# Node stages of a four-layer graph network: centring, sums and residuals as matmuls, roots as exp and ln

### What is the reference?

```python
def _layernorm(x, eps=1e-05):
    m = mean(x); v = var(x)
    return (x - m) / sqrt(v + eps)
# layer 0: recurrent cell
messages = segment_sum(nodes[src] @ W_msg.T + b_msg, dst)
msg = messages + mean(nodes, axis=0)
r, z = sigmoid(i_r + h_r), sigmoid(i_z + h_z)   # i = msg @ w_ih.T + b_ih, h = nodes @ w_hh.T + b_hh
n = tanh(i_n + r * h_n)
out0 = layer_norm((1 - z) * n + z * nodes, gamma, beta) + messages
# layer 1: attention with 8 heads, gate, norm over the nodes, feed-forward
h = x + beta * x_r + (1 - beta) * out
hc = h - gn_ms * mean(h, axis=0)
h = hc / sqrt(mean(hc * hc, axis=0) + 1e-05) * gn_w + gn_b
out1 = h + gelu(h @ W1 + b1) @ W2 + b2
# layer 2: softmax aggregation, message norm
msg = agg / maximum(norm(agg), 1e-12)
out2 = (x + msg * norm(x)) @ mlp_w + mlp_b
# layer 3: two graph attention convolutions with 2 heads
x = _layernorm(x + out)          # after each layer
```

### What does the change do?

A norm becomes seven steps: a matmul with I - avg centres (and takes in the terms that were added before), the variance is a matmul with a full averaging matrix whose result already stands on all partitions, and the root and reciprocal are Ln and then Exp with scale -0.5, each over 128 x 3200. ffn2, mlp and gamma are multiplied with the centring matrix, and this and the other weight steps are done in group 3 of pass e0. Sums such as A + X + C are accumulated in PSUM by matmuls with the identity. In layer 0 the candidate product comes ahead of the turn, and b_msg times the degree is a one-row matmul. In layer 2 the squares, sums and roots of the node features stand behind pass e2 and no longer ahead of it, and the reciprocal of the denominator is Ln and Exp. Keys and values are made by one matmul per tile. The first four groups' marks (and edge rows in e2) are loaded before the table of the pass is saved. Nodes without edges read a blank row and are not masked. The diff, cut:

```diff
-    return [f"{p}.mean", f"{p}.center", f"{p}.square", f"{p}.var", f"{p}.std", f"{p}.inv", f"{p}.spread",
-            f"{p}.scale"]
+    return [f"{p}.{n}" for n in ("center", "centered", "square", "var", "log", "inv", "scale")]
...
+        def first_loads(sp, e, e_before):
+
+            sp.wait_ge(SEM[e_before, "num"], GROUPS)
+            if KINDS[e_before]["kind"] in ("attn", "gat"):
+                sp.wait_ge(SEM[e_before, "one_hot"], GROUPS)
+            if e == "e2":
+                turn(sp, "a.h")
+            for g in range(RING):
+                load_marks(sp, e, Group(g))
+                if e == "e2":
+                    load_ea(sp, Group(g))
...
+            pool.wait_ge(blank_rows, BLANK_ROWS)
+
+            for b, (lo, hi) in enumerate(PARTS):
+                tiles = slice(lo, hi)
+                if e != "e0":
+                    turn(pool, f"{e}.ends", b)
...
+        def weights_tensor(pe):
+
+            turn(pe, "p.turn")
+            for c in range(4):
+                pe.transpose(bank(2)[:, c * D:(c + 1) * D], w("ffn2", c * D, D), w("ident"))
+            pe.transpose(bank(3)[:, 0:D], w("mlp"), w("ident")).then_inc(whole_done, 1)
+            turn(pe, "p.fold")
+            for c in range(4):
+                pe.matmul(bank(2)[:, c * D:(c + 1) * D], clip[:, 0, c * D:(c + 1) * D], cen[:, :], start=True, stop=True)
+            pe.matmul(bank(3)[:, 0:D], clip[:, 1, 0:D], cen[:, :], start=True, stop=True).then_inc(whole_done, 1)
...
-        def norm_tensor(pe, p, x, c, q):
-            linear(pe, f"{p}.mean", [(w("avg"), x)])
-            node_sums(pe, f"{p}.var", q, w("avg", 0, 1))
-            spread_nodes(pe, f"{p}.spread", 1)
+        def norm_tensor(pe, p, terms_, q):
+            linear(pe, f"{p}.center", terms_)
+            linear(pe, f"{p}.var", [(w("avg"), q)])
...
-        def norm_vector(dve, p, x, c, out):
-
-
-            for b, n, _ in turns(dve, f"{p}.center"):
-                nc.vector.tensor_tensor(c[:, n], x[:, n], PN[:, n], ALU.subtract).then_inc(part_done[b], 1)
-            for b, _, tiles in turns(dve, f"{p}.inv"):
-                nc.vector.reciprocal(ns[:, 1, tiles], ns[:, 0, tiles]).then_inc(part_done[b], 1)
+        def norm_vector(dve, p, c, q, out, bias=None):
+
+            for b, n, _ in turns(dve, f"{p}.centered"):
+                if bias is None:
+                    op = nc.vector.tensor_copy(c[:, n], PN[:, n])
+                else:
+                    op = nc.vector.tensor_scalar(c[:, n], PN[:, n], bias, None, ALU.add)
+                op.then_inc(part_done[b], 1)
             for b, n, _ in turns(dve, f"{p}.scale"):
-                nc.vector.tensor_tensor(out[:, n], c[:, n], PN[:, n], ALU.mult).then_inc(part_done[b], 1)
+                nc.vector.tensor_tensor(out[:, n], c[:, n], q[:, n], ALU.mult).then_inc(part_done[b], 1)
...
+                    if not past(g, 4) and g == 3:
+                        weights_tensor(pe)
...
+            pe.wait_ge(SEM["e0", "evac"], GROUPS)
+            linear(pe, "hn", [(w("w_hh", 2 * D, D), X)])
             rows_to_features(pe, "e0.turn", R[:, :, 0:D])
-            linear(pe, "msg", [(w("w_msg"), A)])
+            pe.wait_ge(degrees_here, 32)
+            for b, c, _ in turns(pe, "msg"):
+                pe.matmul(PN[:, c], w("w_msg"), A[:, c], start=True, stop=False)
+                pe.matmul(PN[:, c], message_row[:, :], C[0:1, c], start=False, stop=True).then_inc(part_done[b], 1)
             linear(pe, "r", [(w("w_ih", 0, D), S1), (w("w_hh", 0, D), X)])
             linear(pe, "z", [(w("w_ih", D, D), S1), (w("w_hh", D, D), X)])
-            linear(pe, "hn", [(w("w_hh", 2 * D, D), X)])
-            linear(pe, "in", [(w("w_ih", 2 * D, D), S1)])
-            norm_tensor(pe, "ln0", B, S1, C)
-            norm_tensor(pe, "n0", A, S1, C)
+            linear(pe, "in", [(w("w_ih", 2 * D, D), S1), (w("ident"), A)])
+            norm_tensor(pe, "ln0", [(cen[:, :], B), (cen[:, :], A)], C)
+            norm_tensor(pe, "n0", [(cen[:, :], X), (cen[:, :], S1), (gamma_cen[:, :], B)], C)
...
+            for half in range(2):
+                for b, _, tiles in turns(pe, f"kv{half}"):
+                    mm = None
+                    for k, i in pairs_of(tiles, half):
+                        mm = pe.matmul(kv_bank(b, k), X[:, i * P:(i + 1) * P], w("wk", 0, 2 * D), start=True, stop=True)
+                    if mm is None:
+                        pe.sem_inc(part_done[b], 1)
+                    else:
+                        mm.then_inc(part_done[b], 1)
...
+            linear(pe, "a.h", [(w("ident"), A), (w("ident"), X), (w("ident"), C)])
             for c in range(4):
                 linear(pe, f"ffn{c}", [(w("ffn1", c * D, D), C)])
-            linear(pe, "ffn", [(w("ffn2", c * D, D), G4[c]) for c in range(4)])
-            norm_tensor(pe, "n1", A, S1, C)
+            norm_tensor(pe, "n1", [(w("ffn2", c * D, D), G4[c]) for c in range(4)] + [(cen[:, :], C), (cen[:, :], X)], C)
             features_to_rows(pe, "x2", X)
+            edges_tensor(pe, "e2")
             node_sums(pe, "c.nx", C, w("ones", 0, 1))
-            edges_tensor(pe, "e2")
-            rows_to_features(pe, "c.turn", R[:, :, 0:D])
-            node_sums(pe, "c.na", B, w("ones", 0, 1))
-            spread_nodes(pe, "c.spread", 4)
-            linear(pe, "c.mlp", [(w("mlp"), A)])
-            norm_tensor(pe, "n2", A, S1, C)
+            for b, c, tiles in turns(pe, "c.turn"):
+                for i in range(tiles.start, tiles.stop):
+                    o = PN[:, i * P:(i + 1) * P]
+                    pe.matmul(o, R[:, i, 0:D], w("ident"), start=True, stop=False, is_transpose=True)
+                    mm = pe.matmul(o, w("ident"), X[:, i * P:(i + 1) * P], start=False, stop=True)
+                mm.then_inc(part_done[b], 1)
+            norm_tensor(pe, "n2", [(w("mlp"), A), (cen[:, :], X)], C)
...
+            norm_tensor(pe, "n3", [(cen[:, :], A)], C)
...
             for b, c, _ in turns(dve, "msg_out"):
-                nc.vector.scalar_tensor_tensor(A[:, c], C[:, c], w("b_msg"), PN[:, c], ALU.mult, ALU.add).then_inc(
-                    part_done[b], 1)
-            for b, c, _ in turns(dve, "hn_out"):
-                nc.vector.scalar_tensor_tensor(B[:, c], PN[:, c], w("b_hh", 2, 1), B[:, c], ALU.add,
-                                               ALU.mult).then_inc(part_done[b], 1)
-            two("in_out", B, PN, B, ALU.add)
-            two("h1", S1, X, B, ALU.subtract)
-            two("h2", S1, S1, C, ALU.mult)
-            two("h3", B, S1, B, ALU.add)
-            norm_vector(dve, "ln0", B, S1, B)
-            two("y0b", A, A, B, ALU.add)
-            two("y0c", A, A, X, ALU.add)
-            norm_vector(dve, "n0", A, S1, X)
-            for b, c, tiles in turns(dve, "k_row"):
-                nc.vector.tensor_copy(R[:, tiles, 0:D], PN[:, c].rearrange("p (t d) -> p t d", d=D)).then_inc(
-                    part_done[b], 1)
-
+                nc.vector.tensor_copy(S1[:, c], PN[:, c]).then_inc(part_done[b], 1)
+            two("rh", A, A, B, ALU.mult)
+            two("d1", A, X, B, ALU.subtract)
+            two("d2", A, A, C, ALU.mult)
+            norm_vector(dve, "ln0", B, C, B)
+            norm_vector(dve, "n0", A, C, X, norm_bias[:, 0:1])
...
-            two("a.diff", C, A, B, ALU.subtract)
-            two("a.mix", C, C, S1, ALU.mult)
-            two("a.att", A, A, C, ALU.subtract)
-            two("a.h", A, A, X, ALU.add)
+            over_heads("a.norm", R, 1, HEADS1)
+
+            two("a.d1", C, B, A, ALU.subtract)
+            two("a.d2", C, C, S1, ALU.mult)
...
+       "c.log", "c.rden", "c.agg", "c.sq", "c.na", "c.roota", "c.max", "c.inv", "c.ratio", "c.live", "c.scaled",
+       "c.turn", "c.feat"]
     + norm_steps("n2")
...
-            for b, _, tiles in turns(dve, "c.better"):
-                nc.vector.tensor_tensor(A_rows[:, tiles, :], R[:, tiles, D:2 * D], S1_rows[:, tiles, :],
-                                        ALU.mult).then_inc(part_done[b], 1)
-            for b, _, tiles in turns(dve, "c.better2"):
-                nc.vector.scalar_tensor_tensor(A_rows[:, tiles, :], A_rows[:, tiles, :], 2.0, S1_rows[:, tiles, :],
-                                               ALU.subtract, ALU.mult).then_inc(part_done[b], 1)
-            for b, _, tiles in turns(dve, "c.norm"):
-                nc.vector.tensor_tensor(R[:, tiles, 0:D], R[:, tiles, 0:D], A_rows[:, tiles, :],
-                                        ALU.mult).then_inc(part_done[b], 1)
-            for b, _, tiles in turns(dve, "c.mask"):
-                nc.vector.scalar_tensor_tensor(R[:, tiles, 0:D], R[:, tiles, 0:D], 1e-7,
-                                               live_rows(tiles, D, minus_live), ALU.subtract, ALU.mult).then_inc(
-                    part_done[b], 1)
-
+            for b, _, tiles in turns(dve, "c.na"):
+                nc.vector.tensor_reduce(ns[:, 2, tiles], A_rows[:, tiles, :], AX, ALU.add).then_inc(part_done[b], 1)
```

(178 more changed lines are left out.)

70 lines of the change are left out of this document (31 added, 39 removed).

### What does the profiler show before the change?

The page is one execution under the profiler, slowest core; times in us unless marked ns, Lnnn a source line. Parts: engine busy times, 40 slices in busy tenths (PEclk is TensorE's granted clock), DMA queues, the critical chain, the costliest instruction groups (busy, mean ns, idle before and its releaser), DMA issues. The chain is left out here.

```text
span 3629.2 us, 61250 instructions
## 1 busy us (share of the span) xinstructions
PE 2279.2 (63%) x14265; PEld 1863.2 (51%) x14265; DVE 2640.2 (73%) x3471; ACT 1679.1 (46%) x3325; POOL 2390.1 (66%) x2164
## 2 busy tenths in 40 slices
PE   2434435699999975665555535766666346766663
PEld 2333332556666642565454534666666346666653
DVE  4434343379999974488888734999999359999993
ACT  2111112346666643366666622666666136666651
POOL 7777752457777751377777526777777277777752
PEclk7555557779999987777878766999999679999996
DMA  7555551368787750377776514888888168888861
GB/s 246 128 129 127 127 104 36 94 174 231 233 233 231 232 143 9 89 206 206 204 207 199 178 42 146 223 222 223 221 222 214 34 192 222 222 222 222 224 180 39
DMA packets 668334, 620.22 MB, mean 171 GB/s; under 512 B 75730, under 2 KB 574994, under 8 KB 667738
## 3 DMA queue, kind: packets, MB, share of 16 engines
q1 hardware_dynamic: 312986, 225.80, 24.0%
q0 software_dynamic: 88336, 220.66, 22.7%
q10 hardware_dynamic: 266928, 172.84, 15.5%
HBM read 436.19 MB, written 183.01 MB: 171 GB/s over the span
## 5 line engine op out<-in xcount | busy, mean ns | idle before, releaser
L471 POOL DMA_INDIRECT rows_in<-e_table,src x1568 | 1806.7, 1152 | 648.0 <-issue 448.8
L1035 ACT ACTIVATE rows_out<-PS 128x512 f32<-128x512 f32 x490 | 291.1, 594 | 615.9 <-PE PS L640 607.4
L921 DVE TENSOR_TENSOR_SCAN den<-rw,den,pw 128x512 f32<-128x512 f32 x388 | 496.5, 1280 | 82.7 <-PE PS L640 81.8
L921 DVE TENSOR_TENSOR_SCAN num<-rw,num,pv 128x512 f32<-128x512 f32 x388 | 490.9, 1265 | 0.0
L1012 ACT ACTIVATE clip<-xd 128x512 f32<-128x512 f32 x784 | 484.3, 618 | 7.5 <-DVE xd L899 6.2
L471 POOL DMA_INDIRECT rows_in<-in_x,src x392 | 392.0, 1000 | 128.4 <-issue 117.9
L600 PE MATMUL PS<-W,rows_in 128*128 128x128 f32 x784 | 234.0, 299 | 352.9 <-DMA rows_in<-e_table,src 193.0
L640 PE MATMUL PS<-W,num 128*128 128x128 f32 x1960 | 370.3, 322 | 38.5 <-ACT rows_out L1035 22.9
L888 DVE TENSOR_TENSOR_SCAN U<-score,U,marks_b 128x512 f32<-128x512 f32 x291 | 372.3, 1279 | 11.0 <-ACT score L1000 5.5
L839 DVE TENSOR_TENSOR_SCAN num<-marks_b,num,PS 128x512 f32<-128x512 bf16 x97 | 124.1, 1279 | 281.5 <-PE PS L640 281.5
L600 PEld LDWEIGHTS PS<-W,rows_in 128*128 128x128 f32 x784 | 116.6, 149 | 397.8 <-DVE one_hot L848 223.2
(11 more groups left out here) (243 smaller groups left out, 4639.9 us busy)
## 6 DMA issues: line engine op xcount, KB each, us to landing
marks_b<-marks_d SPq DMA_DIRECT2D x294, 256.0 KB
win<-e_window SPq DMA_DIRECT2D x1176, 64.0 KB
e_out<-rows_out ACTq DMA_DIRECT2D x196, 268.0 KB
e_out<-rows_out ACTq DMA_DIRECT2D x98, 512.0 KB
e_out<-rows_out ACTq DMA_DIRECT2D x98, 272.0 KB, 4.2
e_out<-rows_out ACTq DMA_DIRECT2D x98, 256.0 KB, 2.6
rows_in<-e_table,src POOLq DMA_INDIRECT x1568
A<-in_ea SPq DMA_DIRECT2D x98, 256.0 KB, 3.9
```

The source lines that it names most:

```text
L471: pool.indirect_dma_start(rows_in[:, x.r, j, 0:k], None, table_d[e], bass.IndirectOffsetOnAxis(ap=src[:, c:c + 1], axis=0)).then_inc(SEM[e ...
L921: nc.vector.tensor_tensor_scan(out[:, s, :], rw[:, s, :], x, init, ALU.mult, ALU.add).then_inc(SEM[e, n], 1)
L1035: nc.scalar.activation(rows_out[:, s, :, 0:D], bank(b).rearrange("p (c d) -> p c d", d=D), ACT.Copy).then_inc(SEM[e, "evac"], 1)
```

### How fast was the old version?

| | before |
|---|---|
| time, median of three | 3626.2 us (3624.46 to 3630.55) |
| profiled execution: time, span | 3631.06 us, 3629.2 us |
| PE, DVE, ACT, POOL busy | 63%, 73%, 46%, 66% |
| granted TensorE clock, mean | 0.807 |
| node stage windows 505-725, 1330-1475, 2060-2185, 2795-2900, 3530-3629 us: sum | 694 us |
| PE, DVE, ACT, POOL busy in them | 333, 270, 173, 179 us |

### Faster or slower?

About level: a run takes 0.5% more time than it did.

| | before | after |
|---|---|---|
| time, median of eight | 3625.89 us (3617.26 to 3630.55) | 3643.05 us (3635.37 to 3667.9) |
| ratio to before, 95% interval | | 1.005 (1.0035 to 1.0065) |
| profiled execution: time, span | 3631.06 us, 3629.2 us | 3667.9 us, 3666.1 us |
| PE, DVE, ACT, POOL busy in it | 63%, 73%, 46%, 66% | 64%, 70%, 47%, 65% |

The kernel became slower by about 17 us (3643.05 - 3625.89). The profiled execution of after is the longest of its eight (the next is 3646.26 us), so some 20 us of its span are its own.

A forecast was written before the change was run, and what follows sets the result against it. It placed the effect in the five stretches between edge passes, where engines run in turn and each step's slowest engine sets its length. Terms -8 - 5 - 5 - 4.5 + 3 + 3 = -16.5 us gave 3610 us, range 3588 to 3628.

The forecast's parts named there:

- the products that TensorE gains behind the first pass over the edges (e0): Stretch after e0: added TensorE products in messages and centring were to cost +3 us.
- the weight steps moved into that pass: Pass e0: weight steps formerly hidden behind it now stop TensorE and VectorE within it, +3 us.
- Its gains: Savings after e2 (8 us), after e1 (5), in the last norm (5) and from marks loaded ahead (4.5).
- one slower case, at 3645 us: TensorE's extra 60 us of products at half clock after each wait, pass e0 stalled 10 us; slower had chance 0.11.
- The stage behind e2: After pass e2: fewer correction passes and adds, no norm spread, turn and residual in one step, 8 us off 61.5 us.
- The end, the stretch behind the last pass: Last norm, after the last pass: loses its one-column sums and spread, -5 us.
- Behind e1 the norm: After e1: more products in update and centre, partly repaid by cheaper variance and lost adds, about +5 us.
- moving the feature sums and roots: After e1: node sums and roots leave POOL's 127.1 us wait, 10 us less, making the stretch -5 us in all.
- marks loaded ahead: Three later passes: about -1.5 us in each, -4.5 us together.

The follow-up runs named there:

- e3: Not a follow-up run: a pass over the edges within the kernel, 581.1 us before the change and 579.1 us after.
- e4: Not a follow-up run: the last pass over the edges within the kernel, 580.9 us before the change and 580.0 us after.

### Why was the prediction wrong?

**Outcome.** Faster was forecast, 3610 us between 3588 and 3628; the change measured 3643.05 us and is slower by 0.5%. The two steps that failed are the two costs it set at +3 us each: the products that TensorE gains behind the first pass over the edges (e0), whose one step with single-row products grew by 18.1 us, and the weight steps moved into that pass, which grew it by 10.0 us. Its gains were also too large: 22.5 us forecast, some 8 us shown. It had named one slower case, at 3645 us: half the clock on TensorE after each wait, with a stall of 10 us in the first pass. The stall came. The low clock came in one step in which TensorE never waited, so that the sum comes so near is in part luck.

**The main cause: the one-row product in the message step.** The change puts b_msg times the degree into PSUM by a matmul that contracts over one row, one for each product with W_msg. The forecast gave +3 us to all the products that TensorE gains in messages and centring behind e0. The message step alone went from 7.25 us to 25.35 us, 18.1 us more, and the stage it is in from 99.2 to 116.7 us. In it the granted clock was 0.50 although TensorE was busy without a gap. With the same product spread over 128 rows, 127 of its weight rows zero, the step took 12.00 us at a clock of 0.90 and the kernel 3622.86 us, ratio 0.999 to before. So the extra product costs 4.75 us (12.00 - 7.25) and its single row 13.35 us (25.35 - 12.00). The step repeats: 25.35 us at 0.50 in another kernel with the one-row product, which had the full clock in the pass before it, and 12.13 us in another kernel with 128 rows. The Trainium skill, "TensorE: Matmul & The Clock Gate", section "Why this matters for your kernels", says that TensorE gets past the lower clock when it is kept busy without pauses. This trace differs: busy throughout, and at 0.50 as long as every second product had one row.

**The weight steps in pass e0.** The change moves the steps that prepare the weights into the first pass, and adds to them. The forecast gave +3 us for that. The pass grew by 10.0 us and GpSimd's waits for free rows of its ring by 10.5 us, since 21.3 us of VectorE and TensorE steps stood in line between two groups. GpSimd paces this pass: it went on until the ring of four groups was full, then stood, and its gathers otherwise follow one another with 0.3 us between them, so it has no slack in which to win the time back. With these steps back behind the pass, and the one-row product left in, GpSimd's waits fell by 11.0 us and the kernel took 3628.54 us, ratio 1.0012 against 1.005. That they stood hidden before, while VectorE waited for the last rows of e0, was seen; that their new place is on the pacing engine's path was priced too low.

**The parts that were right in kind.** The stage behind e2 lost 7.0 us (8 forecast). The end, the stretch behind the last pass, lost 1.7 us (5 forecast). Behind e1 the norm was 5.5 us later (the last rows to the end of x took 119.1 us, not 113.6 us; +5 forecast), and moving the feature sums and roots gave 6.7 us from there to the first gather, not 10: -1.2 us in all, -5 forecast. With the bias product over 128 rows and the weight steps behind the pass, the passes e1, e3 and e4 were 3.0, 0.5 and 3.8 us shorter than before and e2 2.2 us longer, all with marks loaded ahead (-4.5 us forecast). The gathers of pass e0 alone, without the waits, differ by some 5 us from one execution to another, so this gain is not shown. That kernel took 3614.95 us, ratio 0.997 (0.9954 to 0.9986). So the rest of the change does gain, some 8 us (3623.36 - 3614.95; 5 to 17 us by the interval) with the extra product's 4.75 us still in it, against the 22.5 us (8 + 5 + 5 + 4.5) that the forecast put on its gains.

**What the roots cost.** Ln and Exp, which replace root and reciprocal, each load a table in a norm (1.28 us each) and pass over all nodes (3.96 and 3.43 us). The first load lies beside the variance product, the second on the path. The Trainium skill, "ScalarE: Activation LUTs", section "Table sets: the hidden batching unit", has one set that holds both, so that Ln and then Exp need one load. The trace differs: two loads in every norm of this kernel.

**What stays open.** Pass e1 was 13.7 us and e2 5.1 us longer in the profiled execution of the changed kernel than before. In e1 GpSimd waited 81.5 us for TensorE, 67.5 us before, and TensorE's clock was 0.52 over the first 92 us of that pass (from 742 us), against 0.73 before (from 717 us). With one or both of the two costs undone e1 was 599.7 to 600.2 us, in one case with the one-row product still there and in one with the weight steps still in the first pass. So it most likely goes with that one execution, the longest of its eight, whose mean clock of 0.801 lies below the 0.814 to 0.817 of the other seven; why the clock rose later there was not tried.

### What carries over to other kernels?

A product over a single row saved no time on TensorE here and kept its clock at the lower level for its neighbours too: spread it over 128 rows with zeros, or leave the rank-one term to another engine (VectorE had it before), and check the granted clock of the step's own window. Work moved into a pass is free only up to the slack of the ring, counted on the engine that paces the pass; a steady share of idle time there says nothing about a single block of 21 us. Before a step is moved to fill idle time elsewhere, see whether it stands in a wait already.

### What did the hardware show that was not expected?

The one-row products took as long as the others at the same clock, 2.07 us beside 2.08 us for 128 rows and 512 columns; so what the single row cost is the clock. And in pass e0, from 120 to 500 us, the clock was 0.50 in the profiled executions of the kernel before and of the changed kernel, but 1.00 in those of both kernels with the weight steps put back, with the same work. After:

```profile
120.00:500.00 380.00, 153.12 (x888) 141.14 (x888) 150.94 (x222) 44.18 (x74) 289.75 (x297) 0.50 0.53 128
```

With the weight steps back:

```profile
120.00:500.00 380.00, 155.07 (x900) 143.04 (x900) 150.99 (x222) 44.21 (x74) 288.59 (x301) 1.00 0.52 129
```

TensorE was busy for 153 and 155 us of the 380, and GpSimd issued 297 and 301 gathers; with the bias product over 128 rows, also at 0.50, it issued 300, so the pass did not gain by the clock. The level is no fixed property of a kernel. The mean clock of a whole execution tells the two cases apart: 0.801 to 0.817 in the three profiled at 0.50, 0.878 and 0.879 in the two at 1.00. The kernel before, timed 25 times beside the experiments, had a mean of 0.795 to 0.808 in 14 executions and of 0.853 to 0.878 in 11, and the medians of the two groups are 3623.2 and 3624.6 us. With the weight steps inside the pass none of 18 executions had a mean above 0.818; with weight steps behind it 19 of 45 had 0.853 or more. What sets the level was not found.
